# Two-layer graph network: half of the adjacency blocks of groups 0 to 8 multiplied as high and low short-float parts

**Profile.** One profiled execution on the slowest core, in us unless ns is written; L12 is line 12 of the kernel. 1 busy time (PEld: TensorE's weight loads), 2 busy tenths in 40 slices (PEclk: granted clock), 3 DMA queues, 4 the chain that ended last, 5 costly groups with the idle time before them and its releaser, 6 DMA issues.

```text
span 1581.1 us, 19906 instructions
## 1 busy us (share of the span) xinstructions
PE 1467.9 (93%) x6685; PEld 1049.8 (66%) x6685; DVE 1230.7 (78%) x1875; ACT 1024.3 (65%) x1009; POOL 24.2 (2%) x35
## 2 busy tenths in 40 slices
PE   5999999999999995799999999999999999999998
PEld 3555544444444442688888888888888887888887
DVE  5666454544544769999999999999999999999990
ACT  3333100000000222899999999999999999999994
POOL 0000000000000000000000000000000000000000
PEclk9999999999999997799999999999999999999999
DMA  7999888888899976244444444444444454444410
GB/s 251 303 305 299 304 307 314 304 312 309 309 349 387 343 266 226 80 164 167 166 166 166 167 166 166 167 168 167 172 170 173 170 173 169 173 170 170 168 35 11
DMA packets 113611, 338.07 MB, mean 214 GB/s; under 512 B 8864, under 2 KB 58016, under 8 KB 95136
## 3 DMA queue, kind: packets, MB, share of 16 engines
q1 hardware_dynamic: 81888, 312.36, 56.5%
q10 hardware_dynamic: 31680, 25.17, 4.8%
HBM read 321.77 MB, written 15.73 MB: 213 GB/s over the span
## 4 chain that ended last, share of the span: by engine, by line
PE 33%; ACT 27%; DVE 19%; issue 19%; DMA 2%; ACTq 1%; DVEq 0%; POOLq 0%; POOL 0%; SPq 0%
PE psum L716 19%; ACT mask L537 10%; ACT probT L600 8%; PE psum L827 7%; ACT psum L580 3%; DVE early L1196 3%; ACT early L590 3%; PE psum L818 2%; DVE early L1205 2%; DMA scratch<-in_x_dram 2%; ACT stage L590 1%; DVE moments L872 1%; DVE early L1184 1%; DVE scratch L1060 1%; ACT scratch L475 1%
## 5 line engine op out<-in xcount | busy, mean ns | idle before, releaser
L827 PE MATMUL psum<-probT,feats 128*128 128x256 f32 x2304 | 559.6, 386 | 56.2 <-ACT probT L600 56.2
L716 PE MATMUL psum<-ring_mem,gated 128*128 128x512 f32 x1152 | 509.0, 594 | 1.0 <-DVE gated L1007 1.0
L827 PEld LDWEIGHTS psum<-probT,feats 128*128 128x128 f32 x2304 | 414.7, 190 | 129.2 <-ACT probT L600 82.9
L716 PEld LDWEIGHTS psum<-ring_mem,gated 128*128 128x128 f32 x1152 | 216.8, 191 | 247.9 <-issue 244.6
L600 ACT ACTIVATE probT<-psum 128x1024 f32<-128x1024 f32 x288 | 302.4, 1050 | 16.3 <-PE psum L818 16.3
L1205 DVE CUSTOM_DVE_ANT_0 stage<-stage,mask 128x3072 f32<-128x3072 f32 x48 | 161.2, 3359 | 9.1 <-DVE stage L1196 9.1
L818 PE MATMUL psum<-ident,early 128*128 128x128 f32 x1152 | 151.1, 275 | 7.7 <-ACT early L590 7.7
L1205 DVE CUSTOM_DVE_ANT_0 early<-early,mask 128x3072 f32<-128x3072 f32 x44 | 147.8, 3359 | 8.2 <-DVE early L1196 8.2
L818 PEld LDWEIGHTS psum<-ident,early 128*128 128x128 f32 x1152 | 134.7, 141 | 25.7 <-issue 10.3
L818 PE MATMUL psum<-ident,stage 128*128 128x128 f32 x1152 | 149.5, 273 | 0.1
L818 PEld LDWEIGHTS psum<-ident,stage 128*128 128x128 f32 x1152 | 133.1, 140 | 17.8 <-issue 2.1
(11 more groups left out here) (115 smaller groups left out, 1114.0 us busy)
## 6 DMA issues: line engine op xcount, KB each, us to landing
ring_mem<-in_adj_cols_dram SPq DMA_DIRECT2D x144, 1024.0 KB, 5.9
early<-in_adj_dram SPq DMA_DIRECT2D x72, 768.0 KB, 5.6
stage<-in_adj_dram SPq DMA_DIRECT2D x72, 768.0 KB, 5.5
early<-in_adj_dram SPq DMA_DIRECT2D x72, 256.0 KB, 3.1
stage<-in_adj_dram SPq DMA_DIRECT2D x72, 256.0 KB, 3.1
scratch<-carry ACTq DMA_DIRECT2D x12, 768.0 KB, 7.9
carry<-scratch ACTq DMA_DIRECT2D x12, 512.0 KB, 9.5
scratch<-in_x_dram SPq DMA_DIRECT2D x12, 256.0 KB, 9.2
```

The costliest lines, as they stand in the source:

```text
L716: mm = pe.matmul(acc0[g % 3], gated[:, c * CB + j, :], slot0[:, j, :], start=c == 0 and j == 0, stop=c == NC - 1 and j == CB - 1)
L827: mm = pe.matmul(acc1[qs], feats[:, blk, :], probT[v % 2][:, j * 2 * P:(j + 1) * 2 * P], start=blk == 0, stop=blk == NT - 1)
```

**Timings so far.**

| what | before |
|---|---|
| median of 3 runs | 1589.36 us (1587.3 to 1594.91) |
| time of the profiled execution | 1582.95 us |
| its span | 1581.1 us |
| TensorE busy | 1467.9 us (93%) |
| VectorE busy | 1230.7 us (78%) |
| ScalarE busy | 1024.3 us (65%) |
| GpSimd busy | 24.2 us (2%) |
| DMA | 338.07 MB, mean 214 GB/s |
| the first layer's large product: matmuls (line 716) | 1152 instructions, 509.0 us |

**Computes.**

```python
h = jnp.maximum(_layernorm(x, axis=-1), 0.0)
# layer 0 of the reference ("layer 1" in the words of the change: the first one)
x_norm = _layernorm(h, g_in, b_in)
logits = x_norm @ Wn + bn                       # 2 columns
gate = y[:, 1]                                  # hard choice from logits + gumbel noise
view2 = (adj * gate[:, None] * gate[None, :]) @ x_norm
fusion_gate = sigmoid(concat([x_norm, view2]) @ Wg + bg)
fused = fusion_gate * (x_norm @ W1 + b1) + (1.0 - fusion_gate) * (view2 @ W2 + b2)
x = x + _layernorm(fused + h, g_out, b_out)
h = jnp.maximum(_layernorm(x, axis=-1), 0.0)
# second layer: attention over the entries of adj
H = h @ W.T + b
e = leaky_relu(adj * (H @ a_s) + adj * (H @ a_r).T, negative_slope=0.2)
x = x + softmax(where(adj > 0, e, -9e15), axis=1) @ H
```

**Patch.** In groups 0 to 8 the last two of the four blocks of each chunk are multiplied in another way. ScalarE copies the `adj` half of the chunk and the matching half of `gated` into short floats (float32r), the high parts; GpSimd subtracts the high parts from the originals and writes the rest as short floats, the low parts. TensorE then adds three short-float products (high by high, high by low, low by high) in place of the one full product. Three buffers hold the parts of `adj`; they lie, with those of `gated`, where the rows loaded ahead for the second layer come later. Those loads therefore start at a later chunk, and in fewer and larger portions. Three steps of each epilogue on TensorE move back by one half chunk, and ScalarE's part of the epilogues is interleaved with its copies.

```diff
--- before.py
+++ after.py
@@ -119,6 +119,11 @@
     assert D == P and NP * PC == NC and VU == 12 and NC * CB == NT and PU > SUPER
     EARLY = 2
     EH = 2 * EARLY
+
+    SB = CB // 2
+    SPLITS = 3
+    SPLIT_GROUPS = NG - 3
+    QX = SPLIT_GROUPS * NC
 
     with ExitStack() as ctx:
         def sb(name, shape, dt=F32):
@@ -178,7 +183,17 @@
             PX = PTL * D
             SCRATCH = 14 * PX
             scratch = sb0("scratch", [P, SCRATCH])
+            GS = NC * SB * D
+            HS = SB * PW
+            with ExitStack() as halves:
+                splits = halves.enter_context(nc.sbuf_tensor("splits", [P, 2 * GS + 2 * SPLITS * HS], F32R))
             early = sb0("early", [P, EARLY * N])
+            assert 2 * GS + 2 * SPLITS * HS <= EARLY * N
+            gated_hi = splits[:, 0:GS].rearrange("p (t d) -> p t d", d=D)
+            gated_lo = splits[:, GS:2 * GS].rearrange("p (t d) -> p t d", d=D)
+            adj_hi = [splits[:, 2 * GS + k * HS:2 * GS + (k + 1) * HS] for k in range(SPLITS)]
+            adj_lo = [splits[:, 2 * GS + (SPLITS + k) * HS:2 * GS + (SPLITS + k + 1) * HS] for k in range(SPLITS)]
+            adj_late = [ring_mem[:, (k + 1) * CHUNK - HS:(k + 1) * CHUNK] for k in range(RINGS)]
 
         x8 = [scratch[:, i * PX:(i + 1) * PX] for i in range(XB)]
         xn8 = [scratch[:, i * PX:(i + 1) * PX] for i in (4, 5)]
@@ -268,6 +283,8 @@
 
         chunk_full = [sem(f"chunk_full{s}") for s in range(RINGS)]
         chunk_summed = sem("chunk_summed")
+        gated_hi_made, gated_lo_made = sem("gated_hi_made"), sem("gated_lo_made")
+        adj_hi_made, adj_lo_made = sem("adj_hi_made"), sem("adj_lo_made")
         acc_copied = sem("acc_copied")
         epi_vec = Steps(sem("epi_vec"), [
             *(f"gpre{t}" for t in range(GT)), *(f"view2_{t}" for t in range(GT)),
@@ -361,14 +378,15 @@
             load_chunk(2)
             load_piece(3)
             load_chunk(3)
-            ahead = [(s, v, w) for c in range(2) for s in range(EARLY) for v, w in LOADS[c]]
+            ahead = [(s, *LOADS[c][k:k + n]) for c in range(2) for s in range(EARLY) for k, n in ((0, 1), (1, 3))]
             for q in range(RINGS, QN):
                 if q % (SUPER * PC) == 0 and XB <= q // (SUPER * PC) + 2 < NP:
                     load_piece(q // (SUPER * PC) + 2)
                 load_chunk(q)
-                if q >= QN - 3 * NC and q % 2 == 0 and ahead:
-                    s, v, w = ahead.pop(0)
-                    load_units(s, s, v, w)
+                if q >= QX + RINGS and q % 2 == 0 and ahead:
+                    s, *units = ahead.pop(0)
+                    for v, w in units:
+                        load_units(s, s, v, w)
 
             for s in range(EARLY, SLOTS1):
                 for c in range(2):
@@ -421,6 +439,22 @@
                     row = 64 * c + 32 * part
                     pool.memset(pick[row:row + 1, c, :], 1.0).then_inc(ident_ready, 1)
 
+            def gated_low(n):
+
+                pool.wait_ge(gated_hi_made, n + 1)
+                pool.tensor_tensor(gated_lo[:, n * SB:(n + 1) * SB, :], gated[:, (n + 1) * CB - SB:(n + 1) * CB, :],
+                                   gated_hi[:, n * SB:(n + 1) * SB, :].bitcast(F32), ALU.subtract).then_inc(gated_lo_made, 1)
+
+            def adj_low(q):
+
+                pool.wait_ge(adj_hi_made, q + 1)
+                pool.tensor_tensor(adj_lo[q % SPLITS], adj_late[q % RINGS], adj_hi[q % SPLITS].bitcast(F32), ALU.subtract).then_inc(adj_lo_made, 1)
+
+            for q in range(QX):
+                adj_low(q)
+                if q < QS and q % SUPER == 0:
+                    gated_low(q // SUPER)
+
             for q in range(NQ):
                 pool.wait_ge(fin_scaled, q + 1)
                 pool.wait_ge(xm_loaded, 16 * (q + 1))
@@ -494,6 +528,24 @@
             piece_parts = {0: piece_seed_x, 1: piece_h, 2: piece_seed_h, 3: piece_normed, 4: piece_turned, 6: piece_exp,
                            8: piece_store}
 
+            def gated_high(n):
+
+                act.wait_ge(*piece_vec.at(n, "gated"))
+                act.activation(gated_hi[:, n * SB:(n + 1) * SB, :], gated[:, (n + 1) * CB - SB:(n + 1) * CB, :],
+                               ACT.Copy).then_inc(gated_hi_made, 1)
+
+            def adj_highs(a, b):
+
+                for q in range(a, min(b, QX)):
+                    act.wait_ge(chunk_full[q % RINGS], 16 * (q // RINGS + 1))
+                    if q >= SPLITS:
+                        act.wait_ge(chunk_summed, q - SPLITS + 1)
+                    act.activation(adj_hi[q % SPLITS], adj_late[q % RINGS], ACT.Copy).then_inc(adj_hi_made, 1)
+
+            def due_at(e, later):
+
+                return QS + (start_of(e) + later) // UC + 2
+
             def load_carry(g):
                 act.dma_start(carry_in, by_tile(carry)[:, bass.ts(g, GT), :]).then_inc(carry_loaded, 16)
                 act.dma_start(tiles(x_in), by_tile(x)[:, bass.ts(g, GT), :]).then_inc(carry_loaded, 16)
@@ -538,22 +590,36 @@
                                scale=STEEP, bias=ones[:]).then_inc(mask_ready, 1)
 
             def epilogue(g):
+                adj_highs(due_at(g, 0), due_at(g, 2))
                 epi_exp(g)
                 if g == NG - 2:
                     masks(0, 0, 1)
                     masks(0, 1, 1)
+                adj_highs(due_at(g, 2), due_at(g, 8))
                 ln_seed(epi_act, epi_vec, g, "out", estat)
+                adj_highs(due_at(g, 8), due_at(g, 12))
                 seed_next(g)
+                adj_highs(due_at(g, 12), due_at(g, 16))
                 epi_turn(g)
-                epi_r(g)
                 if g + 1 < NG - 1:
                     copy_acc(g + 1)
+                adj_highs(due_at(g, 16), due_at(g, 18))
+                epi_r(g)
+                adj_highs(due_at(g, 18), due_at(g + 1, 0))
 
             for v in range(-LEAD, NP * PU):
-                for part, n in due(piece_parts, v):
-                    part(n)
+                n, k = v // PU, v % PU
+                if v >= 0 and k == 0:
+                    gated_high(n)
+                for part, m in due(piece_parts, v):
+                    part(m)
                 if v == 2 - LEAD:
                     gumbel()
+                if v == -1:
+                    adj_highs(0, 1)
+                if v >= 0 and k < SUPER:
+                    adj_highs(SUPER * n + k + 1, SUPER * n + k + 2)
+            adj_highs(QS + 1, due_at(0, 0))
             for stored in h_stored:
                 act.wait_ge(stored, 16 * (NP // XB))
             for stored in c1_stored:
@@ -713,8 +779,19 @@
                 if part == 0 and c == 0 and g >= 3:
                     pe.wait_ge(acc_copied, g - 2)
                 for j in range(part * CB // parts, (part + 1) * CB // parts):
-                    mm = pe.matmul(acc0[g % 3], gated[:, c * CB + j, :], slot0[:, j, :],
-                                   start=c == 0 and j == 0, stop=c == NC - 1 and j == CB - 1)
+                    if g < SPLIT_GROUPS and j >= CB - SB:
+                        if j == CB - SB:
+                            pe.wait_ge(gated_lo_made, c + 1)
+                            pe.wait_ge(adj_lo_made, q + 1)
+                        b = c * SB + j - (CB - SB)
+                        cols = slice((j - (CB - SB)) * PW, (j - (CB - SB) + 1) * PW)
+                        hi, lo = adj_hi[q % SPLITS][:, cols], adj_lo[q % SPLITS][:, cols]
+                        pe.matmul(acc0[g % 3], gated_hi[:, b, :], hi, start=False, stop=False)
+                        pe.matmul(acc0[g % 3], gated_hi[:, b, :], lo, start=False, stop=False)
+                        mm = pe.matmul(acc0[g % 3], gated_lo[:, b, :], hi, start=False, stop=c == NC - 1 and j == CB - 1)
+                    else:
+                        mm = pe.matmul(acc0[g % 3], gated[:, c * CB + j, :], slot0[:, j, :],
+                                       start=c == 0 and j == 0, stop=c == NC - 1 and j == CB - 1)
                 if part == parts - 1:
                     mm.then_inc(chunk_summed, 1)
 
@@ -762,8 +839,8 @@
             events = {}
             for e in range(NG - 1):
                 at = start_of(e)
-                for later, part in ((0, lambda e: epi_mix(e, 0)), (1, lambda e: epi_mix(e, 1)), (15, epi_turn),
-                                    (17, epi_r), (18, epi_h)):
+                for later, part in ((0, lambda e: epi_mix(e, 0)), (1, lambda e: epi_mix(e, 1)), (16, epi_turn),
+                                    (18, epi_r), (19, epi_h)):
                     events.setdefault(at + later, []).append((part, e))
             units = (NG - SUPER) * UG
             for k in range(units):
```

**After the run.** The edit cost 5.6% of the run time.

The changed kernel takes 1680.69 us (median of 4 runs, 1679.43 to 1683.49) against 1591.94 us before: the ratio is 1.0561, 95% interval 1.0533 to 1.059. It is 89 us slower; 33 us less had been forecast. The span of the profiled execution is 1681.1 us, 100 us longer (some 12 of these 100 us come from which executions were profiled: the one before was 9 us under its median, the one after 3 us over it).

The account below looks back on a forecast made before the run. TensorE was taken to bound the first layer: 43 us saved on split blocks, less about 10 us given back, mostly to the DMA limit, leaves 33 us. Predicted 1556 us, between 1541 and 1578 us.

Parts of the forecast that it names:

- The gain on TensorE: Split blocks of groups 0 to 8: 0.66 us instead of 0.86 us each, 216 x 0.20 = 43 us saved.
- a pace of 3.6 us: First layer, split chunks: each, with its share of epilogue work, would fall from about 4.0 us to 3.6 us.
- all of it on the path if the helpers keep up: Groups 0 to 8: TensorE's whole 43 us saving shortens the kernel, provided the helper engines keep pace.
- Nothing else lies on the path: First layer, 160 to 440 us: TensorE, busy 279.70 of 280 us, sets the pace; its savings move the second layer forward.
- The give-back of about 10 us: First layer: first stretch returns about a third of its gain, later one some (late chunks, ScalarE's queue): about 10 us.
- The way to the other side: GpSimd, over 4.1 us per chunk beside VectorE, paces 108 chunks; at 4.3 us, near 1610 us; slower by over 0.5%: 0.08.

**Why the prediction was wrong.**

**The gain on TensorE existed, and was priced a quarter too high.** A split block was to take 0.66 us instead of 0.86 us. The short-float products run 0.23 us apart, so it takes 0.70 us and saves 0.16 us, not 0.20 us: about 34 us over all 216 blocks instead of 43 us. With GpSimd's operations cut to 8 columns and every wait kept, the 72 chunks of groups 3 to 8 took 253.4 us against 276.4 us before: 23 us gained, which is 144 blocks at 0.16 us.

**GpSimd kept up, and that was the wrong question.** It was forecast at 2.9 to 3.9 us for the 1024 columns of a chunk, beside a pace of 3.6 us, and took 2.40 us, less than the range. The forecast had "all of it on the path if the helpers keep up". The step that failed is this one: GpSimd was costed as throughput, one helper beside the others, and as having an effect only if it was slower than the pace. Its 2.4 us per chunk were the main cause of the outcome. With the operations cut to 8 columns the kernel took 1581.33 us instead of 1680.69 us: 99 us, more than the whole loss.

They cost in two ways:

- **They hold VectorE, about 50 to 57 us.** While GpSimd reads the memory, many operations of VectorE stand still until the GpSimd operation ends. A product of 4 columns with two inputs there took 1.21 us instead of 0.16 us, and the normalisation's 128 columns, one input and a number, took 871 ns on average instead of 343 ns. With fills of about the same length in place of the subtraction the kernel took 1623.72 us; the subtraction itself added the other 57 us, of which at most 6 us come from the shorter work on `gated` in that run. GpSimd's operations alone, with full-float products, no copies on ScalarE and nobody waiting for the results, cost 119 us (1709.43 us); they began at the ends of chunks there and may have met VectorE more often, so this shows that the hold costs much and not its share here. In groups 3 to 8 the hold is most of what the 2.4 us cost, 41 of 47 us: TensorE waited 17.2 us in 7 waits for the normalised tile to turn (1.1 us in one wait with the fills) and 13.1 us in 7 for low parts (2.9 us in 3), and the mean granted clock of the stage was 0.95 instead of 1.00.
- **They come late, about 42 us**, 34 of it in the first 36 chunks. This is the difference between the run with fills and the run with 8 columns. It contains some hold as well, since the fills stretched VectorE's single-input operations (128 columns from 344 to 551 ns).

**"Nothing else lies on the path" was wrong for the first stage.** It was read from 160 to 440 us, nearly all of it behind the preparation of `x`, and then used for all 108 chunks, 36 of which run beside the preparation. There TensorE was busy 58.64 of 60 us, but the chain of waits before the change shows a loop of TensorE, VectorE and ScalarE with the same 13.87 us per piece of three chunks: two limits at the same height. A turn rose to 20.5 us. With groups 0 to 2 in full floats again the stage fell from 260.8 to 191.5 us and the kernel to 1607.79 us. Part of the turn was TensorE's clock: after 3.25 us without work it was granted 0.50 of full speed, the 1.2 GHz level, for the next products. The mean granted clock of the first stage fell from 1.00 to 0.92; by that the clock cost at most 0.08 x 260.8 = 21 us there, an estimate. It followed from the waits and is no cause of its own.

**The give-back of about 10 us, mostly to the DMA engines, was wrong.** They were to be asked for 1.00 of their time in the first stretch. Their share fell from 0.91 to 0.61, as TensorE freed the chunks more slowly. Where TensorE was full with the split (with 8 columns subtracted, groups 3 to 8), they carried 342 GB/s at a share of 0.95, TensorE was busy all 151 of 151 us looked at, and nothing was given back.

**The way to the other side had the wrong mechanism.** It was named as sharing of memory between GpSimd and VectorE, but as GpSimd being slowed, to over 4.1 us a chunk. GpSimd stayed at 2.40 us; it was VectorE that stood still. The sum for that case was off too: 4.3 us against the forecast's own 4.0 us a chunk before is 108 x 0.3 = 32 us, near 1621 us and not 1610 us. And one pace for all chunks hid what mattered: before the change a chunk took 4.62 us beside the preparation and 3.84 us behind it. The Trainium skill, page "SBUF — State Buffer", section "Who interferes with whom", has it that issue order decides who blocks. Most pairs agree: where VectorE was held, GpSimd had started first, by 1.19 us, by 0.71 us or by 0.05 us, and where VectorE had started first, by 0.35 us, GpSimd's 256 columns took 0.92 us instead of 0.73 us. In one pair VectorE's record begins 0.05 us ahead of GpSimd's, and VectorE was held nevertheless.

What stays open: how the 74 us of the first stage divide exactly between the hold, the lateness and the clock. The steps from run to run (17 us with 8 columns, for ScalarE's copies and the order of things; 34 us more with fills, for lateness; 23 us more with the real subtraction, for the hold) add up to the loss because they are steps of one ladder, and they lie in one loop and need not be independent. Moving ScalarE's copies earlier gained only 18 us there (1661.92 us in all), since GpSimd's operation then fell on VectorE's chain and held one operation for 2.31 us. Cutting GpSimd's operation into four on top of that gained 15 us more (1647.24 us).

**What to carry to other kernels.**

Before an idle GpSimd is given work, look at what VectorE does at those moments. Where it runs short dependent operations on two inputs in memory, or on one input and a number, each can be held for the length of a GpSimd instruction, and if that chain lies in a loop the cost is paid on every turn. A busy share near 1 doesn't say that an engine is the only limit: follow one turn of the chain of waits and compare its length with the engine's own work. A helper's result that is used in the same turn counts with its latency, not with its throughput.

**What the runs showed of the hardware.**

- The hold is by the instruction and ends with it. GpSimd's operation of 2.38 us held a 4-column operation of VectorE, started 0.1 us behind it, for 2.31 us. Operations of VectorE with one of their two inputs in PSUM kept their time (682 ns before and after).
- In the stretches shown in which GpSimd's instructions follow each other without a gap, VectorE got one of its operations through per instruction: four quarters took 2.79 us, and four 4-column operations beside them 0.65 us each; two whole subtractions took 4.69 us, and four normalisations of 0.34 us beside them 5.34 us together.
- GpSimd's fills, which only write, left VectorE's operations with two inputs at 692 ns and stretched those with one input and a number from 344 to 551 ns. The Trainium skill, page "SBUF — State Buffer", section "Who interferes with whom", says that an instruction that only writes doesn't contend with two-input ones, while `tensor_scalar` can contend in its fast forms; the run agrees.
- At a granted clock of 1.00 a short-float matmul of 512 columns follows the one before by 0.23 us, where a full-float one takes two instructions 0.43 us apart each.
